# Layer norm of x plus adjacency times dropped-out x: partition quarters that hold columns in place of rows

## The chip, the core and the metric

The kernel runs on one core of a Trainium2 chip. The metric is the device time of one execution in microseconds, the median of three runs. A core has TensorE (matrix products), VectorE, ScalarE and GpSimd (element-wise work), SyncE (issues transfers here), and 16 DMA engines that carry bytes between the chip's main memory and the 128 partitions of the on-chip memory. In the profile they are PE (PEld is its weight loading), DVE, ACT, POOL and SP.

## What is computed

```python
def reference(x, adj, L0_gnn_u):          # x, u: 8192 x 64, adj: 8192 x 8192, all float32
    keep = (u >= 0.1).astype(x.dtype)
    x_drop = x * keep / (1.0 - 0.1)
    h = x + jnp.matmul(adj, x_drop)
    m = jnp.mean(h, axis=-1, keepdims=True)
    v = jnp.var(h, axis=-1, keepdims=True)
    return (h - m) / jnp.sqrt(v + 1e-5)
```

The adjacency is dense as far as the kernel knows: 268.4 MB, each element used once for 64 multiplications. TensorE sums over partitions, so it needs the adjacency with its columns (the summed index) on the partitions, while a row-wise load puts rows there. VectorE therefore transposes every piece in blocks of 32 x 32.

## The kernel before

The 8192 rows are worked in G = 4 groups of 2048, the columns in C = 8 chunks of 1024, so 32 chunk steps of 8.4 MB. A chunk comes in two halves of 4 MB, each into one of RING = 3 slots of `adj_in`. `adj_v` (L51) puts 8 consecutive rows on each partition, so a transfer (L166) has 128 x 8 pieces of 1024 elements (4 KB). SyncE issues them in order and waits with `wait_free` (L154) until the last turn of the slot's former half is done. The last two chunks come as 8 transfers of 2 MB (`load_piece`, L168).

VectorE turns each half by four transposes of 128 x 2048 (`turn`, L224), one for each quarter q of the columns, in the order of `turn_order`. A 32 x 32 transpose leaves a row's elements in the partition quarter (32 partitions) in which the row lay. So after it each of the four partition quarters holds other rows, and the same 32 columns stand on all four.

TensorE (`contract`, L348, with `product`, L339) then multiplies quarter by quarter: 32 rows of the array with 64 columns of weights (a 32 x 64 slice of the dropped-out x), and 512 columns of `adj_t` stream past. The four partition quarters r use four row tiles and four banks `acc[r]`; even and odd blocks k use the two column halves of the array, so eight such tiles exist. Since every partition quarter needs the same x, x_drop has to be replicated: `spread_step` (L326) multiplies it with a selection matrix, and ScalarE (`copy_spread`, L187) copies the result to `x_rep`, once per chunk, two chunks ahead.

At the end of a group ScalarE copies the sums out (`copy_sums`, L195), TensorE folds the two column halves and turns the result to rows (`fold_tiles`, L370), VectorE adds the residual (`add_residual`, L238), takes the row statistics (L249, L254, L258), and GpSimd takes the root, normalises and stores (L416, L428), then reloads `h` with the next group's x (L412). These steps lie between the turns of the next group. For the last group there is a shorter path: the last chunk's second half of the columns is multiplied half by half (`contract_last`, L361), and `last_rows_part` (L278) does three parts of the rows.

x and u come in 8 pieces of 256 KB each (`load_x`, L146), the first two pairs issued by ScalarE, six by GpSimd, four of them after a `drop` (L219) has freed the staging slot.

Of the kernel before, what the change touches and what calls it, by code (L numbers as in the profile page):

```python
# [25 lines left out]
def build(nc, x, adj, u, out):  # L26
    N, D = x.shape
    E = 2
    RE = 8
    G = 4  # L30
    ROWS = N // G
    TILES = ROWS // P
    KC = 1024
    C = N // KC
    CHUNKS = G * C
    BLOCKS = KC // (2 * B * E)
    CW = KC // (P * E)
    COLS = TILES * B
    HALVES = TILES // RE
    RING = 3  # L40
    SPAN = TILES * D
    TH = TILES // 2
    PIECE = CW * E * D
    STAGES = 4
    TURNS = Q * HALVES
    LC = CHUNKS - 1
    assert COLS == 512 and PIECE == 512 and SPAN == 2 * 512 and HALVES == 2 and TH == RE and BLOCKS == 2 * Q

    adj_v = adj.rearrange("(g i p e) k -> g i p e k", i=HALVES, p=P, e=RE)  # L51


    x_k = x.rearrange("(c w p e) d -> c p w (e d)", w=CW, p=P, e=E)
    u_k = u.rearrange("(c w p e) d -> c p w (e d)", w=CW, p=P, e=E)

    x_v = x.rearrange("(w p e) d -> p w (e d)", p=P, e=RE)
    out_v = out.rearrange("(w p e) d -> p w (e d)", p=P, e=RE)

    with ExitStack() as ctx:  # L60
# [8 lines left out]

        adj_in = sb("adj_in", [P, RING, RE, KC])  # L70
        adj_t = sb("adj_t", [P, Q, BLOCKS * COLS])
        x_drop = sb("x_drop", [P, C, PIECE])
        x_rep = sb("x_rep", [P, 2, Q, PIECE])
        sel = sb("sel", [P, P])
        fold = sb("fold", [P, D])
        sums = sb("sums", [P, TILES * P])

        x_in = sums[:, :].rearrange("p (i f) -> p i f", f=PIECE)
        h = sb("h", [P, SPAN])
        stats = sb("stats", [P, TILES, 6])  # L80
        mean_var = sb("mean_var", [P, TILES, 2])
        var_eps = sb("var_eps", [P, TILES])
        neg_half = sb("neg_half", [P, TILES])
        rstd = sb("rstd", [P, TILES])
        acc = [psum(f"acc{i}", [P, 512]) for i in range(Q)]
        spread = [psum(f"spread{i}", [P, 512]) for i in range(Q)]
        agg = spread[0:2]

        adj_loaded = [sem(f"adj_loaded{i}") for i in range(RING)]
        x_loaded = [sem(f"x_loaded{i}") for i in range(C)]  # L90
        h_loaded = sem("h_loaded")
        x_dropped = sem("x_dropped")
        spread_ready = sem("spread_ready")
        spread_copied = sem("spread_copied")
        turned = sem("turned")
        quarter_used = sem("quarter_used")
        sums_copied = sem("sums_copied")
        agg_ready = sem("agg_ready")
# [6 lines left out]
        row_ready = sem("row_ready")  # L105
        out_stored = sem("out_stored")
        last_used = sem("last_used")
        piece_loaded = [[sem(f"piece_loaded{n}_{i}") for i in range(2 * HALVES)] for n in range(2)]
        last_added = sem("last_added")
        last_agg = sem("last_agg")  # L110
        last_h = sem("last_h")
        last_stats = sem("last_stats")
        last_aggregated = sem("last_aggregated")
        last_var = sem("last_var")
        last_rstd = sem("last_rstd")
        last_centred = [sem(f"last_centred{i}") for i in range(2)]
        last_rows = [sem(f"last_rows{i}") for i in range(2)]

        LAST_PARTS = ((0, TH, 0), (TH, TH + TH // 2, 2), (TH + TH // 2, TILES, 3))
# [3 lines left out]


        TURN_ORDER = ((0, 0), (1, 0), (2, 0), (0, 1), (3, 0), (1, 1), (2, 1), (3, 1))

        HALF_ORDER = ((0, 0), (1, 0), (2, 0), (3, 0), (0, 1), (1, 1), (2, 1), (3, 1))

        PIECE_ORDER = ((0, 0), (1, 0), (0, 1), (1, 1), (2, 0), (3, 0), (2, 1), (3, 1))

        def turn_order(n):
            return PIECE_ORDER if n >= LC - 1 else HALF_ORDER if n == LC - 2 else TURN_ORDER

        def turns(n, q, i):

            return n * TURNS + turn_order(n).index((q, i)) + 1

        def tiles_h(b):
            return h[:, b * 512:(b + 1) * 512].rearrange("p (n d) -> p n d", d=D)

        def store_last(eng, b):
            eng.wait_ge(last_rows[b], b + 1)
            eng.dma_start(out_v[:, (G - 1) * HALVES + b, :], h[:, b * 512:(b + 1) * 512]).then_inc(last_stored[b], 16)
            eng.wait_ge(last_stored[b], 16)

        def load_x(eng, i):  # L146
            eng.dma_start(x_in[:, i % STAGES, :].rearrange("p (w f) -> p w f", w=CW), x_k[i]).then_inc(x_loaded[i], 16)  # L147
            eng.dma_start(x_drop[:, i, :].rearrange("p (w f) -> p w f", w=CW), u_k[i]).then_inc(x_loaded[i], 16)  # L148

        block = ctx.enter_context(nc.Block())  # L150

        @block.sync
        def _(sp):
            def wait_free(m):  # L154
                if m >= RING:
                    n, half = divmod(m - RING, HALVES)
                    sp.wait_ge(turned, turns(n, Q - 1, half))

            for g in range(G):
                for c in range(C):  # L160
                    if g * C + c == LC - 1:
                        break
                    for i in range(HALVES):
                        m = (g * C + c) * HALVES + i
                        wait_free(m)
                        sp.dma_start(adj_in[:, m % RING, :, :], adj_v[g, i, :, :, c * KC:(c + 1) * KC]).then_inc(adj_loaded[m % RING], 16)  # L166

            def load_piece(n, a, i):  # L168
                lo = a * (KC // 2)
                k = N - (CHUNKS - n) * KC + lo  # L170
                sp.dma_start(adj_in[:, (n * HALVES + i) % RING, :, lo:lo + KC // 2],
                             adj_v[G - 1, i, :, :, k:k + KC // 2]).then_inc(piece_loaded[n - LC + 1][a * HALVES + i], 16)

            for n in (LC - 1, LC):
                for a in range(2):
                    for i in range(HALVES):
                        if a == 0:
                            wait_free(n * HALVES + i)
                        load_piece(n, a, i)
            store_last(sp, 1)  # L180

        @block.scalar
        def _(act):
            load_x(act, 0)
            load_x(act, 1)

            def copy_spread(s):  # L187

                act.wait_ge(spread_ready, s + 1)
                if s >= 2:  # L190
                    act.wait_ge(quarter_used, (s - 1) * Q)
                for q in range(Q):
                    nc.scalar.activation(x_rep[:, s % 2, q, :], spread[q][:, :], COPY).then_inc(spread_copied, 1)  # L193

            def copy_sums(g):  # L195
                if g == G - 1:
                    act.wait_ge(quarter_used, LC * Q + E)
                    act.wait_ge(last_used, E)
                else:
                    act.wait_ge(quarter_used, (g + 1) * C * Q)  # L200
                if g > 0:
                    act.wait_ge(agg_ready, 2 * g)
                for q in range(Q):
                    dst = sums[:, :].rearrange("f (n q r) -> f q n r", q=Q, r=B)[:, q]
                    nc.scalar.activation(dst, acc[q][:, :].rearrange("f (n r) -> f n r", r=B), COPY).then_inc(sums_copied, 1)  # L205

            copy_spread(0)
            copy_spread(1)
            for g in range(G):
                for c in range(C):  # L210
                    if c == C - 1:
                        copy_sums(g)
                    if g * C + c + 2 < CHUNKS:
                        copy_spread(g * C + c + 2)
            store_last(act, 0)

        @block.vector
        def _(dve):
            def drop(i):  # L219
                dve.wait_ge(x_loaded[i], 32)  # L220
                nc.vector.scalar_tensor_tensor(out=x_drop[:, i, :], in0=x_drop[:, i, :], scalar=P_DROP,  # L221
                                               in1=x_in[:, i % STAGES, :], op0=ALU.is_ge, op1=ALU.mult).then_inc(x_dropped, 1)

            def turn(n, q, i):  # L224

                m = n * HALVES + i
                slot = m % RING
                if n >= LC - 1:
                    dve.wait_ge(piece_loaded[n - LC + 1][q // E * HALVES + i], 16)
                else:  # L230
                    dve.wait_ge(adj_loaded[slot], (m // RING + 1) * 16)
                if n > 0:
                    dve.wait_ge(quarter_used, (n - 1) * Q + q + 1)  # L233
# [12 lines left out]
            def row_stats(g, b):  # L246
                dve.wait_ge(h_ready, 2 * g + b + 1)
                for n in range(b * TH, (b + 1) * TH):
                    nc.vector.bn_stats(out=stats[:, n, :], in_=h[:, n * D:(n + 1) * D]).then_inc(stats_ready, 1)  # L249
# [237 lines left out]
```

## Time and profile before

| | |
|---|---|
| median of 3 runs | 717.76 us (717.59 to 719.01) |
| the profiled execution | 717.6 us, its span 715.5 us |
| busy in the span | PE 550.2, PEld 213.9, DVE 594.7, ACT 75.3, POOL 42.8 us |
| read and written | 274.73 MB and 2.10 MB |
| mean granted clock of TensorE | 0.912 of full speed |

The span runs from the first to the last instruction of the profiled execution; 2.1 us of its time lie around it. An engine's busy time is the union of its instructions. The DMA share is the mean busy share of the 16 DMA engines. "Idle before, releaser" is the time an engine stood still just ahead of an instruction, put down to what ended it. Matrix products are pipelined, so that the durations of single ones overlap.

### The profile page before, as it was taken

The numbers are of one execution on the slowest core, as the hardware profiler recorded it, in microseconds if no ns is written. First come the engines' busy times: TensorE is split into PE (matmuls) and PEld (weight loads), VectorE is DVE, ScalarE is ACT, GpSimd is POOL, SyncE is SP. The second block draws the span as 40 slices with busy tenths as digits, with TensorE's granted clock in tenths as the row PEclk, the third lists the DMA queues.
The fourth block names the chain that finished last, engine by engine and source line by source line (L and its number), as shares of the span: only waits on it lengthen the run. The fifth ranks groups of instructions, "written<-read, shape, count | busy, mean of one in ns | idle before, by whom it ended". The sixth has DMA issues, their size and how long they took to land.

```text
span 715.5 us, 18464 instructions
## 1 busy us (share of the span) xinstructions
PE 550.2 (77%) x8704; PEld 213.9 (30%) x8704; DVE 594.7 (83%) x415; ACT 75.3 (11%) x145; POOL 42.8 (6%) x48
## 2 busy tenths in 40 slices
PE   1196687987779798686878977787777988877974
PEld 0032223333224233232224333222232432323333
DVE  0496888898888989887879998887987898999886
ACT  1101111001121100111120111111012111001101
POOL 4001000000000000040000000021000000004002
PEclk9998899999999989898998999899898999989997
DMA  9999999999999999999999999999999999999970
GB/s 325 386 387 396 409 408 409 408 408 409 406 404 408 401 400 409 403 393 411 408 408 405 402 405 409 405 405 399 409 407 406 398 405 408 409 404 373 389 278 32
DMA packets 75163, 278.00 MB, mean 389 GB/s; under 512 B 1488, under 2 KB 3536, under 8 KB 75088
## 3 DMA queue, kind: packets, MB, share of 16 engines
q1 hardware_dynamic: 70864, 268.70, 95.0%
q0 software_dynamic: 1968, 6.82, 2.7%
q8 instruction: 68, 1.11, 0.6%
q10 hardware_dynamic: 2256, 1.31, 0.6%
q14 instruction: 7, 0.06, 0.0%
HBM read 274.73 MB, written 2.10 MB: 387 GB/s over the span
## 4 chain that ended last, share of the span: by engine, by line
DMA 66%; DVE 13%; PE 11%; issue 9%; DVEq 0%; ACTq 0%
DMA adj_in<-adj 62%; DVE adj_t L236 12%; PE acc L344 9%; DMA x_drop<-u 4%; PE spread L372 1%; PE spread L344 1%; DVE stats L286 0%; PE acc L372 0%; DVEq L233 0%; DVE mean_var L289 0%; DVE h L282 0%; DVE h L294 0%; DVE x_drop L221 0%; DVEq L60 0%; ACTq L147 0%
## 5 line engine op out<-in xcount | busy, mean ns | idle before, releaser
L236 DVE STREAM_TRANSPOSE adj_t<-adj_in 128x2048 f32<-128x2048 f32 x256 | 567.4, 2278 | 92.7 <-DMA adj_in<-adj 82.3
L344 PE MATMUL acc<-adj_t,x_rep 32*64 32x512 f32 (+1 forms) x8192 | 495.6, 638 | 127.1 <-DVE adj_t L236 127.1
L344 PEld LDWEIGHTS acc<-adj_t,x_rep 32*64 32x64 f32 x8192 | 186.1, 143 | 433.7 <-issue 269.1
L193 ACT ACTIVATE x_rep<-spread 128x512 f32<-128x512 f32 x128 | 66.2, 606 | 542.6 <-PE spread L336 542.6
L336 PE MATMUL spread<-x_drop,sel 32*128 32x512 f32 x256 | 38.4, 671 | 28.2 <-DVE x_drop L221 28.2
L418 POOL TENSOR_TENSOR rstd<-var_eps,neg_half 128x16 f32<-128x16 f32 x3 | 8.8, 2931 | 554.7 <-DVE var_eps L258 554.7
L336 PEld LDWEIGHTS spread<-x_drop,sel 32*128 32x128 f32 x256 | 10.4, 190 | 54.2 <-DVE x_drop L221 30.6
L221 DVE SCALAR_TENSOR_TENSOR x_drop<-x_drop,sums 128x512 f32<-128x512 f32 x8 | 5.3, 660 | 22.2 <-DMA x_drop<-u 22.2
L205 ACT ACTIVATE sums<-acc 128x512 f32<-128x512 f32 x16 | 8.3, 602 | 79.4 <-PE acc L344 50.9
L372 PEld LDWEIGHTS spread<-fold,sums 128*128 128x128 f32 x96 | 10.9, 192 | 2.4 <-issue 2.4
L372 PE MATMUL spread<-fold,sums 128*128 128x64 f32 x96 | 11.4, 276 | 0.0
L147 POOL DMA_DIRECT2D sums<-x x6 | 4.7, 784 | 41.3 <-DVE x_drop L221 40.6
L436 POOL TENSOR_TENSOR rstd<-var_eps,neg_half 128x4 f32<-128x4 f32 (+1 forms) x3 | 4.0, 1349 | 45.2 <-DVE var_eps L291 45.2
L249 DVE BATCH_NORM_STATS2 stats<-h 128x6 f32<-128x64 f32 x48 | 6.4, 206 | 0.0
L424 POOL TENSOR_TENSOR h<-h,rstd 128x1024 f32<-128x1024 f32 x3 | 5.7, 1904 | 0.4
L420 POOL TENSOR_TENSOR h<-h,mean_var 128x1024 f32<-128x1024 f32 x3 | 5.7, 1903 | 0.0
L148 POOL DMA_DIRECT2D x_drop<-u x6 | 4.5, 751 | 0.0
L413 POOL DMA_DIRECT2D h<-x x4 | 2.9, 724 | 25.2 <-DMA out<-h 25.2
L243 DVE SCALAR_TENSOR_TENSOR h<-spread,h 128x512 f32<-128x512 f32 x6 | 3.8, 667 | 0.0
L344 PE MATMUL spread<-adj_t,x_rep 32*64 32x256 f32 x128 | 3.8, 377 | 0.0
L372 PE MATMUL acc<-fold,sums 128*128 128x64 f32 x32 | 3.8, 276 | 0.0
L372 PEld LDWEIGHTS acc<-fold,sums 128*128 128x128 f32 x32 | 3.6, 192 | 0.4 <-issue 0.4
(23 smaller groups left out, 24.9 us busy)
## 6 DMA issues: line engine op xcount, KB each, us to landing
adj_in<-adj SPq DMA_DIRECT2D x60, 4096.0 KB, 18.7
adj_in<-adj SPq DMA_DIRECT2D x8, 2048.0 KB, 17.3
h<-x POOLq DMA_DIRECT2D x4, 512.0 KB, 8.2
sums<-x POOLq DMA_DIRECT2D x6, 256.0 KB, 6.7
x_drop<-u POOLq DMA_DIRECT2D x6, 256.0 KB, 7.7
out<-h POOLq DMA_DIRECT2D x3, 512.0 KB, 8.9
sums<-x ACTq DMA_DIRECT2D x2, 256.0 KB, 12.2
x_drop<-u ACTq DMA_DIRECT2D x2, 256.0 KB, 20.0
```

The costliest lines, as they stand in the source:

```text
L147: eng.dma_start(x_in[:, i % STAGES, :].rearrange("p (w f) -> p w f", w=CW), x_k[i]).then_inc(x_loaded[i], 16)
L193: nc.scalar.activation(x_rep[:, s % 2, q, :], spread[q][:, :], COPY).then_inc(spread_copied, 1)
L205: nc.scalar.activation(dst, acc[q][:, :].rearrange("f (n r) -> f n r", r=B), COPY).then_inc(sums_copied, 1)
L221: nc.vector.scalar_tensor_tensor(out=x_drop[:, i, :], in0=x_drop[:, i, :], scalar=P_DROP, in1=x_in[:, i % STAGES, :], op0=ALU.is_ge, op1=A ...
L236: nc.vector.transpose(dst[:, i], src[:, q // E, q % E]).then_inc(turned, 1)
L249: nc.vector.bn_stats(out=stats[:, n, :], in_=h[:, n * D:(n + 1) * D]).then_inc(stats_ready, 1)
L336: last = nc.tensor.matmul(spread[q][:, :], sel[part, :], x_drop[part, s % C, :], start=True, stop=True)
L344: return nc.tensor.matmul(bank[r][half * D:(half + 1) * D, dst_cols], x_rep[part, (g * C + c) % 2, kq, col:col + D], adj_t[part, q, k * CO ...
L372: last = nc.tensor.matmul(dst[:, k * D:(k + 1) * D], sums[:, n * P:(n + 1) * P], fold[:, :], start=True, stop=True)
L418: nc.gpsimd.tensor_tensor(rstd[:, :], var_eps[:, :], neg_half[:, :], ALU.pow).then_inc(rstd_ready, 1)
L420: nc.gpsimd.tensor_tensor(h_rows, h_rows, mean_var[:, :, 0:1].broadcast_to([P, TILES, D]), ALU.subtract).then_inc(centred, 1)
L424: nc.gpsimd.tensor_tensor(h_rows, h_rows, rstd[:, :].rearrange("p (n d) -> p n d", d=1).broadcast_to([P, TILES, D]), ALU.mult).then_inc(ro ...
```

## The change

The layout is turned round. The columns are cut into Q = 4 quarters of W = 2048, and a partition quarter now holds one column quarter. A slab is 32 rows with all their columns: 4 column quarters x 32 rows are the 128 partitions, each with 2048 elements (8 KB) of one row, 1 MB in all. A group is 128 rows, four slabs n; there are 64 groups and 256 slabs. `adj_in` is a ring of 12 slabs. The row order within a group takes 32 rows with a step of two from each quarter of the matrix, so that the fold leaves two neighbouring rows (`e`) of a partition side by side in `h`.

- SyncE: four transfers of x (512 KB, one partition quarter each), then one transfer per slab, with a wait on the turn of the slab twelve before; the last group in three cuts of the columns (`LAST_CUTS`), four transfers each; the last store.
- ScalarE: four transfers of u, one copy of 128 x 128 sums per group, the stores of all other rows, 64 KB each.
- VectorE: all eight drops first; then one transpose of 128 x 2048 per slab. A group's turns wait until TensorE has used the group two before. Residual, statistics and epsilon of eight groups (a part) at a time, between the turns of the next part; the residual is read from `x_sb`, which keeps all of x.
- TensorE: per group 64 products of 128 rows x 64 columns that stream 128 columns, alternately into the two column halves of one bank, and within them, at a quarter, the fold of the group before. `x_rep`, `sel` and the spreading are gone.
- GpSimd: root and normalising of each part of eight groups. It issues no transfers.

The diff's core (new lines; the old functions that fall away are those named above):

```diff
-    adj_v = adj.rearrange("(g i p e) k -> g i p e k", i=HALVES, p=P, e=RE)
+    W = N // Q
+    RING = 12
+    PART = 8
+    adj_v = adj.rearrange("(n j r e) (w c) -> j e n w r c", n=Q, r=B, e=E, w=Q)
+    x_v = x.rearrange("(n j s e) d -> n s j (e d)", n=Q, s=B, e=E)
+    out_v = out.rearrange("(n j s e) d -> j n s (e d)", n=Q, s=B, e=E)
+    PARTS = tuple((t * PART, (t + 1) * PART) for t in range(GROUPS // PART - 1)) + (
+        (LG - 7, LG - 3), (LG - 3, LG), (LG, LG + 1))
+    LAST_CUTS = ((0, W // 2), (W // 2, 3 * W // 4), (3 * W // 4, W))
...
+        adj_in = sb("adj_in", [P, RING, W])
+        adj_t = sb("adj_t", [P, 2, BLOCKS * P])
+        x_sb = sb("x_sb", [P, BLOCKS * D])
...
+        def load_x(eng, n):
+            eng.dma_start(x_sb[n * B:(n + 1) * B, :].rearrange("p (j f) -> p j f", f=E * D), x_v[n]).then_inc(x_loaded, 16)
...
+        def store_rows(eng, j, done):
+            lo = cols_of(2 * j).start
+            eng.dma_start(out_v[j], h[:, lo:lo + E * D]).then_inc(done, 16)
...
+            for n in (0, 1, 2, 3):
+                load_x(sp, n)
+            for m in range(LG):
+                for n in range(Q):
+                    i = m * Q + n
+                    if i >= RING:
+                        sp.wait_ge(turned, i - RING + 1)
+                    sp.dma_start(adj_in[:, i % RING, :], adj_v[m // E, m % E, n]).then_inc(adj_loaded[i % RING], 16)
+            for a, (lo, hi) in enumerate(LAST_CUTS):
+                for n in range(Q):
+                    i = LG * Q + n
+                    if a == 0:
+                        sp.wait_ge(turned, i - RING + 1)
+                    sp.dma_start(adj_in[:, i % RING, lo:hi], adj_v[LG // E, LG % E, n][:, :, lo:hi]).then_inc(last_loaded[a][n], 16)
...
+            def drop(i):
+                part = slice(i * XJ * E * D, (i + 1) * XJ * E * D)
+                if i == 0:
+                    dve.wait_ge(x_loaded, 2 * Q * 16)
+                nc.vector.scalar_tensor_tensor(out=x_drop[:, part], in0=x_drop[:, part], scalar=P_DROP, in1=x_sb[:, part],
+                                               op0=ALU.is_ge, op1=ALU.mult).then_inc(x_dropped, 1)
+            def turn(m, n, lo=0, hi=W):
+                src = adj_in[:, (m * Q + n) % RING, lo:hi].rearrange("p (j s e) -> p e j s", s=B, e=E)
+                dst = adj_t[:, m % 2, :].rearrange("p (j e n r) -> p n e j r", e=E, n=Q, r=B)
+                nc.vector.transpose(dst[:, n, :, lo // (B * E):hi // (B * E)], src).then_inc(turned, 1)
...
+            def product(m, k, start, stop):
+                half = k % 2
+                return nc.tensor.matmul(acc[m % 2][half * D:(half + 1) * D, 0:P], x_drop[:, k * D:(k + 1) * D],
+                                        adj_t[:, m % 2, k * P:(k + 1) * P], start=start, stop=stop)
...
+            def contract(m):
+                pe.wait_ge(turned, (m + 1) * Q)
+                if m >= 2:
+                    pe.wait_ge(sums_copied, m - 1)
```

## Rows read from the trace of the kernel before

**Rows 1.** The page's summary and its slices of the span.

```profile
PE 550.2 (77%) x8704; PEld 213.9 (30%) x8704; DVE 594.7 (83%) x415; ACT 75.3 (11%) x145; POOL 42.8 (6%) x48
...
DMA  9999999999999999999999999999999999999970
```

**Rows 2.** The page's DMA queues (packets, MB, share of 16 engines) and issues.

```profile
q1 hardware_dynamic: 70864, 268.70, 95.0%
...
q10 hardware_dynamic: 2256, 1.31, 0.6%
...
HBM read 274.73 MB, written 2.10 MB: 387 GB/s over the span
...
adj_in<-adj SPq DMA_DIRECT2D x60, 4096.0 KB, 18.7
...
h<-x POOLq DMA_DIRECT2D x4, 512.0 KB, 8.2
```

**Rows 3.** Stages: start:end, length, busy PE PEld DVE ACT POOL, clock, DMA share, GB/s.

```profile
100.00:200.00 100.00, 80.59 (x1272) 30.66 (x1280) 86.79 (x41) 10.32 (x20) 0.00 (x0) 0.91 1.02 408
...
40.00:660.00 620.00, 502.12 (x7872) 191.42 (x7864) 537.90 (x346) 65.77 (x128) 26.16 (x17) 0.91 1.02 404
...
684.00:688.00 4.00, 1.91 (x24) 0.77 (x32) 4.00 (x2) 0.00 (x0) 0.00 (x0) 0.72 1.05 386
...
692.00:715.50 23.50, 13.55 (x344) 10.00 (x328) 16.91 (x50) 2.06 (x4) 5.12 (x4) 0.80 0.10 37
```

**Rows 4.** Who waited for whom: us in total, times, longest.

```profile
PE acc L344 <- DVE adj_t L236: 127.1, 39, 6.8
DVE adj_t L236 <- DMA adj_in<-adj: 82.3, 36, 5.2
```

**Rows 5.** The page's chain that ended last, by engine.

```profile
DMA 66%; DVE 13%; PE 11%; issue 9%; DVEq 0%; ACTq 0%
```

**Rows 6.** Timeline of the first 40 us: start, length, engine, line.

```profile
14.01 0.69 DVE L221 SCALAR_TENSOR_TENSOR x_drop<-x_drop,sums 128x512 f32<-128x512 f32 x1 [14.01 <-DMA x_drop<-u]
...
19.12 2.31 DVE L236 STREAM_TRANSPOSE adj_t<-adj_in 128x2048 f32<-128x2048 f32 x1 [4.42 <-DMA adj_in<-adj]
```

**Rows 7.** Timeline of the last 20 us.

```profile
709.83 1.38 POOL L436 TENSOR_TENSOR rstd<-var_eps,neg_half 128x4 f32<-128x4 f32 x1 [0.51 <-DVE var_eps L291]
...
712.62 0.35 SPq L143 DMA_DIRECT2D out<-h  x1
```

**Rows 8.** Groups by line and shape: busy us, mean ns of one, idle before.

```profile
L236 DVE STREAM_TRANSPOSE adj_t<-adj_in 128x2048 f32<-128x2048 f32 x256 | 567.4, 2278 | 92.7 <-DMA adj_in<-adj 82.3 <-PE acc L344 10.3
...
L193 ACT ACTIVATE x_rep<-spread 128x512 f32<-128x512 f32 x128 | 66.2, 606 | 542.6 <-PE spread L336 542.6
L336 PE MATMUL spread<-x_drop,sel 32*128 32x512 f32 x256 | 38.4, 671 | 28.2 <-DVE x_drop L221 28.2
L372 PE MATMUL spread<-fold,sums 128*128 128x64 f32 x96 | 11.4, 276 | 0.0
...
L249 DVE BATCH_NORM_STATS2 stats<-h 128x6 f32<-128x64 f32 x48 | 6.4, 206 | 0.0
...
L221 DVE SCALAR_TENSOR_TENSOR x_drop<-x_drop,sums 128x512 f32<-128x512 f32 x8 | 5.3, 660 | 22.2 <-DMA x_drop<-u 22.2
...
L243 DVE SCALAR_TENSOR_TENSOR h<-spread,h 128x512 f32<-128x512 f32 x6 | 3.8, 667 | 0.0
...
L254 DVE BATCH_NORM_AGGREGATE mean_var<-stats 128x2 f32<-128x6 f32 x48 | 3.4, 151 | 0.0
...
L258 DVE TENSOR_SCALAR var_eps<-mean_var 128x16 f32<-128x16 f32 x3 | 0.4, 133 | 0.0
```

**Rows 9.** Timeline of TensorE within one quarter of a chunk.

```profile
220.38 5.83 PE L344 MATMUL acc<-adj_t,x_rep 32*64 32x512 f32 x104
220.86 0.18 PEld L344 LDWEIGHTS acc<-adj_t,x_rep 32*64 32x64 f32 x8 [0.25 <-issue]
221.29 0.18 PEld L344 LDWEIGHTS acc<-adj_t,x_rep 32*64 32x64 f32 x8 [0.25 <-issue]
```

More of the change, by code:

```diff
@@ L153, in _ @@
         def _(sp):
[L154 to L166, printed above, removed]
@@ L195, in copy_sums @@
[L195 to L205, printed above, removed]
@@ L207, in _, with copy_sums @@
[L207 to L215, printed above, removed]
+            def copy_sums(m):
+                act.wait_ge(group_used, m + 1)
+                if m >= 2:
+                    act.wait_ge(folded, m - 1)
+                nc.scalar.activation(sums[:, m % 2, :], acc[m % 2][:, 0:P], COPY).then_inc(sums_copied, 1)
@@ new lines, in store_part @@
+            def store_part(t):
+                lo, hi = PARTS[t]
+                act.wait_ge(rows_ready, t + 1)
+                for j in range(lo // E, hi // E):
+                    store_rows(act, j, out_stored[t % 2])
+            for n in (2, 3, 0, 1):
+                load_u(act, n)
+            for m in range(GROUPS):
+                copy_sums(m)
+                if m % PART == 5 and m > PART:
+                    store_part(m // PART - 1)
+            store_part(POOL_PARTS - 1)
+            act.wait_ge(last_rows, 3)
@@ L324, in _ @@
+            dve.wait_ge(group_used, LG - 1)
+            for a, (lo, hi) in enumerate(LAST_CUTS):
+                for n in range(Q):
+                    dve.wait_ge(last_loaded[a][n], 16)
+                    turn(LG, n, lo, hi)
+            for t in (POOL_PARTS, POOL_PARTS + 1):
+                add_residual(t)
+                row_stats(t, *PARTS[t])
+                aggregate_stats(t)
+                add_eps(t)
+                normalise_last(t)
         @block.tensor
         def _(pe):
-            def spread_step(s):
-                if s < C:
-                    pe.wait_ge(x_dropped, s + 1)
-                if s == 0:
-                    pe.wait_ge(const_ready, 2)
-                else:
-                    pe.wait_ge(spread_copied, s * Q)
-                for q in range(Q):
-                    part = slice(q * B, (q + 1) * B)
-                    last = nc.tensor.matmul(spread[q][:, :], sel[part, :], x_drop[part, s % C, :], start=True, stop=True)
-                last.then_inc(spread_ready, 1)
@@ L361, in contract_last @@
-            def contract_last(q, i):
-                pe.wait_ge(turned, turns(LC, q, i))
-                for k in range(BLOCKS):
-                    for r in range(Q):
-                        last = product(spread if i else acc, G - 1, C - 1, q, k, r, slice(0, COLS // 2),
-                                       slice(i * COLS // 2, (i + 1) * COLS // 2),
-                                       i == 1 and q == E and k < 2, q == Q - 1 and k >= BLOCKS - 2)
-                last.then_inc(last_used, 1)
@@ new lines, in fold_group @@
+            def fold_group(m):
+                t = part_of(m)
+                if m == 0:
+                    pe.wait_ge(const_ready, 1)
+                if m == PARTS[t][0] and t >= 2:
+                    pe.wait_ge(h_ready, t - 1)
+                k = m - PARTS[t][0]
+                pe.wait_ge(sums_copied, m + 1)
+                nc.tensor.matmul(agg[t % 2][:, k * D:(k + 1) * D], sums[:, m % 2, :], fold[:, :], start=True, stop=True).then_inc(folded, 1)
+            def contract(m):
+                pe.wait_ge(turned, (m + 1) * Q)
+                if m >= 2:
+                    pe.wait_ge(sums_copied, m - 1)
+                for k in range(BLOCKS):
+                    if m == 0 and k % (XJ * E) == 0:
+                        pe.wait_ge(x_dropped, k // (XJ * E) + 1)
+                    if m > 0 and k == BLOCKS // 4:
+                        fold_group(m - 1)
+                    last = product(m, k, k < 2, k >= BLOCKS - 2)
+                last.then_inc(group_used, 1)
@@ L410, in _ @@
+            for m in range(LG):
+                contract(m)
+            pe.wait_ge(sums_copied, LG - 1)
+            for a, (lo, hi) in enumerate(LAST_CUTS):
+                pe.wait_ge(turned, LG * Q + (a + 1) * Q)
+                for k in range(lo // B, hi // B):
+                    if k == BLOCKS // 4:
+                        fold_group(LG - 1)
+                    last = product(LG, k, k < 2, k >= BLOCKS - 2)
+            last.then_inc(group_used, 1)
+            fold_group(LG)
         @block.gpsimd
```

416 lines of the change are left out of this document (127 added, 289 removed).

## The prediction

> **What bounds the kernel now.** I read the page's summary and slices first, then the queue table, the table of stages, the waits, the costliest groups, and the timeline at both ends. The reader should see one thing in the slices: the DMA row is full from the first slice to the 38th while TensorE, VectorE and the others have gaps [rows 1]. The queue table gives the reason: 268.70 MB of the 274.73 MB read go over SyncE's queue, that is the adjacency [rows 2]. In the long middle (40 to 660 us) all 16 engines are busy (share 1.02), moving 404 GB/s, or 25.3 GB/s per engine; the best stage has 408 [rows 3]. VectorE is the second: 537.90 us busy of 620 there. It waits 82.3 us for adjacency transfers and TensorE waits 127.1 us for VectorE [rows 4], and in the chain DMA has 66%, VectorE 13%, TensorE 11% [rows 5]. The rest of the span is its ends: the first turn starts at 19.12 us [rows 6], and from 692 us on DMA is all but idle (share 0.10) while 23.5 us of products, folds and row statistics run [rows 3, 7]. So the adjacency's bytes over the rate of the engines that carry them set this time, and they will set the next one; what a change does to that rate counts before all else.
>
> **Part by part. The adjacency transfers.** Before, 60 transfers of 4 MB and 8 of 2 MB; the memory side of each is 1024 row pieces of 4 KB (128 partitions times 8 rows), the on-chip side starts with 128 partitions. After, 252 transfers of 1 MB and the last group's 12 smaller ones: the memory side is written `w r c`, that is 4 x 32 x 2048, since a quarter of the partitions holds a quarter of the columns; the on-chip side stays 128 x 2048. The pieces grow from 4 to 8 KB. Two things follow.
>
> First the piece. At 2 KB pieces (684 to 688 us) the 16 engines moved 386 GB/s, 2048 x 16 / 386 = 84.9 ns a piece; at 4 KB the best stage has 408 GB/s, 160.6 ns [rows 3]. So 2048 bytes more cost 75.7 ns, and I estimate 8 KB at 160.6 + 2 x 75.7 = 312 ns, or 26.3 GB/s per engine. The other bound is that nothing is gained: 25.3 GB/s, 324 ns.
>
> Second, and this decides: how many engines share a transfer. I take it that a transfer is dealt out by its outermost dimension on both sides. Before, this was 1024 and 128 in all that runs long, and 128 in the small ones, which 16 engines can share evenly, and the engines are all full. After, it is 4 on the memory side: four engines get 32 pieces each, twelve get none, and the next slab goes to the same four. No row of before has a transfer with an outer dimension under 128, so the trace neither shows nor excludes it; the bounds of the term are sharing by 4 and by 16. I take 4, because each of the four entries is whole on both sides (one column range, one partition quarter), while 16 would need both patterns to be cut inside their outer entry. Price: 64 groups x 4 slabs x 32 pieces = 8192 pieces for each of the four, x 312 ns = 2556 us (at 324 ns, 2654 us); by 16, 2048 pieces each, x 312 = 639 us (664).
>
> The Trainium skill (DMA: Bandwidth & Descriptors, on why a DMA increments its semaphore by 16) states it so: the engines used are the largest number up to 16 that divides the slowest dimension of both sides, and on the queues of SyncE and ScalarE they are the lowest-numbered ones. By that rule it is 4 here, always the same 4; no run here shows it yet.
>
> **x and u.** Before, 16 transfers of 256 KB, six pairs issued by GpSimd between drops. After, eight of 512 KB in pieces of 512 bytes, 32 partitions each (shared by 16), four on SyncE ahead of the first slab and four on ScalarE. The ScalarE queue of before carried 2048 such pieces and 128 of 2 KB: 0.6% of 16 x 715.5 us is 68.7 us, less 128 x 84.9 ns leaves 57.8 us, 28 ns a piece [rows 2]. 8192 pieces over 16 engines: 512 x 28 = 14.3 us in front of the stream. The residual loads go (4 x 512 KB, about 5 us of all engines [rows 2]), since x stays on chip. All eight drops now wait for the last of x and u: 8 x 0.66 = 5.3 us [rows 8] on VectorE ahead of the first turn, queued behind it all turns and thus TensorE; by then slabs lie ready and the ring of twelve goes on filling, so I cost it at nothing (5.3 us if the ring were full).
>
> **The spreading** (32 steps, 38.4 us of TensorE, 66.2 us of ScalarE) goes [rows 8]; TensorE is not the bound, so nothing is gained but the wait for it at the start. GpSimd's wait on stores and its reloads go too, likewise beside the stream.
>
> **Turns.** 256 again, less the last group's cut into three (12 small ones for 4), of the same 128 x 2048 and the same two-element read stride; 567.4 us in all, 2.22 us apart [rows 8]. Per group 4 x 2.22 = 8.9 us. The residual of 8 groups adds 0.67 + 8 x 0.133 + 8 x 0.071 + 0.13 = 2.4 us [rows 8]. With slabs 10 us apart this is idle time's work. A group needs `group_used` of the one two before; TensorE has long finished it.
>
> **Products.** Before 4096 products of 32 rows x 64 columns streaming 512 columns, each two instructions; at the full clock 8 instructions start every 0.43 us [rows 9]. After 4096 of 128 rows x 64 columns streaming 128: a quarter of the stream, four times the rows, the same work for the array provided the two column halves still run side by side. One instruction of 512 columns takes 0.43 us of streaming, so one of 128 takes 0.107; two per product, two side by side: 64 x 0.107 = 6.9 us per group. If the halves do not run together, 13.7 us. Under the forecast a group arrives each 4 x 9.98 = 40 us, so either hides. The fold of 128 x 128 (0.12 us an instruction [rows 8]) comes once a group, hidden as well.
>
> The Trainium skill (TensorEngine Tiling (Array Packing), tiling modes) lists two tiles of 128 x 64 for an undivided row side, which agrees with 6.9 us. The rows show side-by-side work only for 32-row tiles [rows 9].
>
> **Stores.** 32 of 64 KB, each again with an outer dimension of 4 (`n`): 128 pieces of 512 bytes, dealt to the same four engines: 1024 x 28 ns = 28.7 us in the stream. Bounds: 7.2 us if 16 share them; 0 is excluded, since the engines have no idle time.
>
> **The end.** Before, 715.5 - 692 = 23.5 us. After, behind the last landing: one turn of 512 columns (2.27 / 4, 0.6), 16 products (32 instructions at 0.107, 3.4 us if one by one, half of that side by side; I take 3.4, as TensorE comes out of idling: after its waits before, from 684 us, the granted clock was a mean of 0.72 of full [rows 3]), a copy 0.3, a fold 0.5, then for one group: residual 0.2, statistics 0.21 + 0.16, epsilon 0.17, root 1.2, scaling 0.2, store 2.5 [rows 7, 8], and some 1.0 for the hand-overs: 10.3 us.
>
> **Sum for the profiled execution:** 1.8 (start of the stream) + 14.3 + 2556 + 28.7 + 10.3 = 2611 us of span; 717.6 - 715.5 = 2.1 us lie around it (its 717.6 is 0.2 us below the median): 2613 us. With 324 ns a piece it is 2711; if a lone engine overlaps its pieces more, so that they cost 300 ns, 2515. The forecast's own range is 2500 to 2720.
>
> **Rivals.** (1) *All 16 engines share a slab, and the kernel is faster.* For it: every transfer seen so far fills 16 engines [rows 2, 3]. Against it: none of them begins with 4. Time: 1.8 + 14.3 + 639 + 7.2 + 10.3 + 2.1 = 675 us; at 324 ns 700 us; the middle is 680. VectorE (8.9 us a group, 9.2 with its residual) then stays just below the slab stream (9.98 us), so DMA remains the bound; the gain is the shorter end and start. This is the case in which the change brings what its parts promise. (2) *16 engines share, but the column halves do not run together over 128 rows*: TensorE becomes the bound once a group of 64 products takes more than 9.98 us; at 13.7 us it is 64 x 13.7 + 25 (start) + 10 = 912 us, and with weight loads laid bare (0.12 us against 0.107 an instruction [rows 8]) 1018 us. For it: no 128 x 64 product in the trace. Against it: halves run side by side over the same 32 rows now [rows 9]. (3) *The slabs are slower for another reason*, such as whole rows of 32 KB read in neighbouring pieces, or two quarters' worth of engines at work: anything from 720 to 1500 us. For it only that the pattern is new.
>
> **How the numbers follow.** Forecast 0.60, rival 1 0.31, rival 2 0.04, rival 3 0.05. A measurement of this kernel can tell 0.2% from no change, 716.3 to 719.2 us. Faster is rival 1: 0.31 less the little of it that could end near 717, so 0.30; same 0.01; slower 0.69. The time is that of the forecast, 2613 us. Forecast and rival 1 must both lie in the range for 8 in 10, so it reaches from 668 to 2720 us.
>
> **What would show it.** Forecast right: DMA share near 0.25 and some 105 GB/s through all slices; TensorE and VectorE in bursts with idle time put down to `adj_in<-adj`; slabs in steady state landing 10 us after each other. Rival 1: share 1.0, 410 to 425 GB/s, end of the stream near 662 us. Rival 2: VectorE waiting for TensorE (`group_used`), DMA share near 0.7. Each step has its own check: the piece (GB/s over the number of busy engines), the start (first turn near 23 us), the end (last slab's landing to the span's end, 10 us). What would make me wrong is above all that the dealing goes by something other than the outermost dimension.

## The result and the profile after

The changed kernel takes 2581.03 us (median of 4 runs, 2577.8 to 2581.88) against 718.38 us: 3.592 times as long, 95% interval 3.586 to 3.598. The forecast was 2613 us, by the case that each slab is carried by four DMA engines only.

The page of the kernel after, its summary, slices and queues, beside [rows 1, 2]:

```profile
PE 624.1 (24%) x8320; PEld 583.7 (23%) x8320; DVE 617.1 (24%) x424; ACT 19.1 (1%) x65; POOL 30.4 (1%) x34
...
DMA  4222222222222222222222222222222222222222
GB/s 139 107 107 107 107 107 106 107 107 107 107 107 107 107 106 106 107 107 107 106 107 107 107 107 106 107 107 107 107 106 107 107 107 107 107 107 107 106 107 87
...
q1 hardware_dynamic: 39140, 270.60, 25.1%
q10 hardware_dynamic: 8252, 4.13, 0.6%
...
DMA 95%; SPq 5%; issue 0%; DVE 0%; POOL 0%; POOLq 0%
```

The bytes are the same (270.60 MB on SyncE's queue for 268.70) and VectorE does about the work it did (617.1 us busy for 594.7); TensorE's goes from 550.2 to 624.1, its weight loads from 213.9 to 583.7. But the DMA row has fallen from 9 to 2 tenths and the rate from 404 to 107 GB/s. Since the row is a mean over 16 engines, a share of a quarter can mean that all rest three quarters of the time or that four are always at work. The queue line tells that the pieces were not slow: 25.1% of 16 x 2576 us is 10,345 us of piece time for 39,140 packets, of which 32,256 are slabs' 8 KB pieces. Even if all of that time went to the slabs' pieces, it would be 321 ns each, near the forecast's 312. So at any time four pieces were under way. Which engines carried them the line does not say; the experiments do.

VectorE's turns show the rhythm of the slabs (timeline of the kernel after; start, length, engine, line), beside [rows 6, 7]:

```profile
29.45 4.91 DVE L180 SCALAR_TENSOR_TENSOR x_drop<-x_drop,x_sb 128x512 f32<-128x512 f32 x8 [29.45 <-DMA x_drop<-u]
34.27 2.30 DVE L186 STREAM_TRANSPOSE adj_t<-adj_in 128x2048 f32<-128x2048 f32 x1
41.52 2.31 DVE L186 STREAM_TRANSPOSE adj_t<-adj_in 128x2048 f32<-128x2048 f32 x1 [4.95 <-DMA adj_in<-adj]
51.37 2.31 DVE L186 STREAM_TRANSPOSE adj_t<-adj_in 128x2048 f32<-128x2048 f32 x1 [7.53 <-DMA adj_in<-adj]
...
1013.57 2.31 DVE L186 STREAM_TRANSPOSE adj_t<-adj_in 128x2048 f32<-128x2048 f32 x1 [7.54 <-DMA adj_in<-adj]
1015.93 3.08 PEld L268 LDWEIGHTS acc<-adj_t,x_drop 128*64 128x64 f32 x32 [32.12 <-DVE adj_t L186]
1015.93 3.32 PE L268 MATMUL acc<-adj_t,x_drop 128*64 128x128 f32 x32 [31.88 <-DVE adj_t L186]
...
1019.55 5.46 PE L268 MATMUL acc<-adj_t,x_drop 128*64 128x128 f32 x96
...
1023.41 2.31 DVE L186 STREAM_TRANSPOSE adj_t<-adj_in 128x2048 f32<-128x2048 f32 x1 [7.54 <-DMA adj_in<-adj]
```

A slab lands every 9.85 us. VectorE works 2.31 us of it and waits 7.54; TensorE does a group in some 9 us and then waits 32. The table of waits puts it in one line each, where [rows 4] had 127.1 and 82.3 us:

```profile
PE acc L268 <- DVE adj_t L186: 1946.7, 66, 63.6
DVE adj_t L186 <- DMA adj_in<-adj: 1922.9, 263, 8.6
```

### The profile page after: what moved, and what is told of

Same layout as the page of the kernel before. It is cut to its first block, busy times and chain, and to the rows that moved or that the text cites. A ratio compares the mean times of both kernels' runs of the same rounds, so it can differ in the third digit from the quotient of the medians.

```text
span 2576.0 us, 17707 instructions
## 1 busy us (share of the span) xinstructions
PE 624.1 (24%) x8320; PEld 583.7 (23%) x8320; DVE 617.1 (24%) x424; ACT 19.1 (1%) x65; POOL 30.4 (1%) x34
## 3 DMA queue, kind: packets, MB, share of 16 engines
q1 hardware_dynamic: 39140, 270.60, 25.1%
## 4 chain that ended last, share of the span: by engine, by line
DMA 95%; SPq 5%; issue 0%; DVE 0%; POOL 0%; POOLq 0%
DMA adj_in<-adj 95%; SPq L136 3%; SPq L142 1%; SPq L115 0%; DVE adj_t L186 0%; POOL rstd L310 0%; POOLq L52 0%; DVE stats L200 0%; DVE mean_var L207 0%; DVE h L218 0%; DVE h L194 0%; DVE var_eps L212 0%
## 5 line engine op out<-in xcount | busy, mean ns | idle before, releaser
L268 PE MATMUL acc<-adj_t,x_drop 128*64 128x128 f32 x8192 | 595.3, 315 | 1946.7 <-DVE adj_t L186 1946.7
L186 DVE STREAM_TRANSPOSE adj_t<-adj_in 128x2048 f32<-128x2048 f32 (+2 forms) x264 | 593.2, 2247 | 1922.9 <-DMA adj_in<-adj 1922.9
L268 PEld LDWEIGHTS acc<-adj_t,x_drop 128*64 128x64 f32 x8192 | 556.6, 163 | 1968.3 <-DVE adj_t L186 1951.8
L310 POOL TENSOR_TENSOR rstd<-var_eps,neg_half 128x8 f32<-128x8 f32 (+3 forms) x10 | 13.9, 1391 | 2540.3 <-DVE var_eps L212 2540.3
L279 PE MATMUL agg<-fold,sums 128*128 128x64 f32 x128 | 37.6, 389 | 0.5 <-ACT sums L153 0.5
L153 ACT ACTIVATE sums<-acc 128x128 f32<-128x128 f32 x64 | 17.8, 278 | 2543.6 <-PE acc L268 2543.6
L279 PEld LDWEIGHTS agg<-fold,sums 128*128 128x128 f32 x128 | 27.1, 265 | 19.0 <-issue 19.0
L317 POOL TENSOR_TENSOR h<-h,mean_var 128x512 f32<-128x512 f32 (+1 forms) x8 | 8.0, 994 | 0.0
L321 POOL TENSOR_TENSOR h<-h,rstd 128x512 f32<-128x512 f32 (+1 forms) x8 | 7.9, 990 | 1.2
L194 DVE SCALAR_TENSOR_TENSOR h<-agg,x_sb 128x512 f32<-128x512 f32 (+3 forms) x10 | 5.5, 550 | 1.9 <-PE agg L279 1.9
```

The lines of the kernel that those rows point to most:

```text
L153: nc.scalar.activation(sums[:, m % 2, :], acc[m % 2][:, 0:P], COPY).then_inc(sums_copied, 1)
L186: nc.vector.transpose(dst[:, n, :, lo // (B * E):hi // (B * E)], src).then_inc(turned, 1)
L194: nc.vector.scalar_tensor_tensor(out=h[:, part_cols(t)], in0=bank, scalar=1.0 / (1.0 - P_DROP), in1=x_sb[:, lo * D:hi * D], op0=ALU.mult, ...
L268: return nc.tensor.matmul(acc[m % 2][half * D:(half + 1) * D, 0:P], x_drop[:, k * D:(k + 1) * D], adj_t[:, m % 2, k * P:(k + 1) * P], star ...
L279: nc.tensor.matmul(agg[t % 2][:, k * D:(k + 1) * D], sums[:, m % 2, :], fold[:, :], start=True, stop=True).then_inc(folded, 1)
L310: nc.gpsimd.tensor_tensor(rstd[:, tiles], var_eps[:, tiles], neg_half[:, tiles], ALU.pow).then_inc(rstd_ready, 1)
```

## The experiments

**The outermost count, alone.** Theory: a transfer is dealt out by its outermost dimension. Rival: the slabs' memory addresses, or pieces of 8 KB, are slow. Three kernels keep pieces and bytes and change only how the 128 pieces of a slab are written, as 2 x 64, 8 x 16 or 16 x 8 in place of 4 x 32. Other rows then stand together in a slab, so these kernels do not compute the reference. In the diffs of this section `...` marks what is left out, among it the same change to the last group's transfers and waits:

```diff
-    adj_v = adj.rearrange("(n j r e) (w c) -> j e n w r c", n=Q, r=B, e=E, w=Q)
+    adj_v = adj.rearrange("(a m r) (w c) -> m w a r c", a=8, r=16, w=Q)    # or 2 and 64, 16 and 8
...
-                    sp.dma_start(adj_in[:, i % RING, :], adj_v[m // E, m % E, n]).then_inc(adj_loaded[i % RING], 16)
+                    sp.dma_start(adj_in[:, i % RING, :], adj_v[m, n]).then_inc(adj_loaded[i % RING], 16)
...
```

> As outer8, with 2 x 64 x 2048 (the output isn't the reference's). Theory: 2 engines, DMA share 0.125, 53 GB/s, a slab every 19.7 us, 5050 us for the slabs and about 5100 us in all. Rival (addresses): about 2580 us. A rival by which 4 is a floor that any odd pattern falls to: 2580 us too.

> The slab's memory side is 8 x 16 x 2048 in place of 4 x 32 x 2048: 128 pieces of 8 KB as before, over the whole run the same 268 MB, but other rows stand together in a slab, so the output isn't the reference's. Theory (a transfer is dealt out by its outermost dimension): 8 engines, DMA share 0.5, about 213 GB/s, a slab every 4.93 us, 256 x 4.93 = 1262 us for the slabs and 1315 us in all. Rival (the memory addresses of whole rows, or of 8 KB pieces, are slow): as after, about 2580 us, with share 0.25 or with longer pieces.

> As outer8, with 16 x 8 x 2048 (the output isn't the reference's). Theory: 16 engines, DMA share 1.0, a slab every 2.47 us if the 309 ns a piece hold with all engines busy, 632 us for the slabs. The stores keep their outer 4 and lie on four of the engines, so those carry 28 us more: 690 to 710 us in all. Rival (addresses or pieces): still near 2580 us.

Measured: 5093.5 us with 2, 1356.6 us with 8, 1050.9 us with 16, one run each. The slices of the three pages (in the order 2, 8, 16; DMA share, then GB/s):

```profile
DMA  2111111111111111111111111111111111111111
GB/s 79 53 54 54 53 53 53 53 54 53 54 54 53 54 53 53 54 53 54 53 53 54 53 54 53 54 54 53 54 53 54 53 53 54 53 53 54 53 54 50
```

```profile
DMA  7555555555555555555555555555555555555542
GB/s 185 138 149 179 208 214 213 209 213 211 213 213 214 211 209 213 213 213 208 210 213 214 213 212 213 213 214 207 212 213 213 214 208 212 213 214 213 208 194 97
```

```profile
DMA  9999999999999999999999999999999999999993
GB/s 237 220 221 225 229 227 227 229 236 257 270 256 277 265 272 263 260 251 247 263 324 325 297 306 280 280 274 291 284 255 270 262 286 309 307 283 286 292 262 113
```

The share is 2, 4 (after), 8 and 16 sixteenths, and up to 8 the rate settles at 26.7 GB/s times the count: 53, 107, 213. The dealing is shown. By the Trainium skill (DMA: Bandwidth & Descriptors, on why a DMA increments its semaphore by 16) the engines used are the largest number up to 16 that divides both sides' slowest dimension; the shares measured here agree. But 16 broke the expectation of 690 to 710 us: all engines are busy and move 220 to 325 GB/s in place of 421. So there is a second cost. The four engines of after do not meet it (107 GB/s from the second slice on), but the eight of outer8 do at first: their share is 5 tenths throughout, yet the slices after the first have 138, 149 and 179 GB/s before they settle at 213. That is part of why outer8 ended 41.6 us above the 1315 expected.

**Which engines.**

```diff
-                for n in range(Q):                      # SyncE, all slabs
+                for n in range(0, Q, 2):                # SyncE, the even ones
...
+            def odd_slabs(m):                           # ScalarE, three groups ahead of copy_sums
+                for n in (1, 3):
+                    i = m * Q + n
+                    if i >= RING:
+                        act.wait_ge(turned, i - RING + 1)
+                    act.dma_start(adj_in[:, i % RING, :], adj_v[m // E, m % E, n]).then_inc(adj_loaded[i % RING], 16)
```

> The slabs are those of after (outer 4); SyncE issues the even ones and ScalarE the odd ones, on its own queue. Theory, in the form that the four engines are always the same, whatever queue: nothing is gained, DMA share 0.25 and about 2580 us. Rival (each queue has four engines of its own, or the queue and not the engines is the limit): share 0.5 and about 1320 us.

Measured: 2671.4 us. The stage 100 to 600 us (length, busy PE PEld DVE ACT POOL, clock, DMA share, GB/s):

```profile
100.00:600.00 500.00, 123.42 (x1646) 115.66 (x1648) 117.70 (x68) 3.33 (x12) 3.73 (x3) 0.62 0.25 106
```

The share stays at 0.25: both queues use the same four engines. Nothing is gained. This single run is 90 us slower than after, and the table of waits has two lines for it:

```profile
PE agg L290 <- ACT sums L153: 262.7, 8, 44.9
...
DVE adj_t L197 <- PE acc L279: 79.1, 6, 14.4
```

TensorE's fold waited 262.7 us for ScalarE's copies of the sums, where after has 0.5 us, and VectorE 79.1 us for TensorE. ScalarE now issues and waits for slabs between its copies, which is the likely reason; an order that spares the copies was not tried.

**The piece.**

```diff
-                    sp.dma_start(adj_in[:, i % RING, :], adj_v[m // E, m % E, n]).then_inc(adj_loaded[i % RING], 16)
+                    for lo in (0, W // 2):
+                        sp.dma_start(adj_in[:, i % RING, lo:lo + W // 2], adj_v[m // E, m % E, n][:, :, lo:lo + W // 2]).then_inc(adj_loaded[i % RING], 16)
...
```

> After, with each slab as two transfers of 128 partitions x 1024 (outer 4 as in after): pieces of 4 KB in place of 8 KB, nothing else. Theory: four engines as in after, a piece costs 160 ns by the estimate of the prediction, so a slab 64 x 160 = 10.2 us: 2690 us against 2581. If the piece size costs nothing: 2581.

Measured: 2611.1 us, between the two expectations (2690 and 2581) and nearer to the one by which the piece costs nothing. Turns of that kernel:

```profile
1003.70 2.31 DVE L187 STREAM_TRANSPOSE adj_t<-adj_in 128x2048 f32<-128x2048 f32 x1 [7.87 <-DMA adj_in<-adj]
1013.69 2.31 DVE L187 STREAM_TRANSPOSE adj_t<-adj_in 128x2048 f32<-128x2048 f32 x1 [7.67 <-DMA adj_in<-adj]
```

A slab takes 9.98 us: 64 pieces of 156.0 ns, against 32 of 307.8 in after. With four engines at work, what a piece costs beyond its bytes is 2 x 156.0 - 307.8 = 4.2 ns, where the forecast's 312 rests on 9 ns.

**All 16 engines, the same bytes to the same places.** Each slab in four transfers, one per partition quarter, so that both sides start with 32:

```diff
-                    sp.dma_start(adj_in[:, i % RING, :], adj_v[m // E, m % E, n]).then_inc(adj_loaded[i % RING], 16)
+                    for w in range(Q):
+                        sp.dma_start(adj_in[w * B:(w + 1) * B, i % RING, :], adj_v[m // E, m % E, n, w]).then_inc(adj_loaded[i % RING], 16)
...
-                    dve.wait_ge(adj_loaded[i % RING], (i // RING + 1) * 16)
+                    dve.wait_ge(adj_loaded[i % RING], (i // RING + 1) * 16 * Q)
...
```

> Each slab comes as four transfers of 32 partitions x 2048 (one column quarter each): the very same bytes, pieces and places as after, with an outermost dimension of 32 on both sides; 1020 + 48 issues. Theory (dealt out by the outermost dimension): 16 engines, share 1.0, 690 to 710 us, the higher end if the stores, still with outer 4, hold up four of the engines; SyncE's issues, 4 x 0.54 = 2.2 us a slab, stay just below the 2.47 us of a slab. Rival (addresses of whole rows): no better than 2500 us. Rival 2 of the prediction (the column halves of TensorE not side by side) would give 900 us or more.

Measured: 1140.3 us (four runs, 1117.9 to 1189.4), 1.56 to 1.66 times the 717.7 us of before. So undoing the outer 4 takes 56% off, which again is the dealing; yet it is 430 us above the 690 to 710 expected. Its stage 100 to 600 us:

```profile
100.00:600.00 500.00, 264.34 (x3500) 246.81 (x3496) 253.71 (x161) 7.48 (x27) 11.12 (x9) 0.76 1.02 227
```

All 16 engines are busy for 227 GB/s, 14.2 each: a piece of 8 KB takes 577 ns where one of four engines needs 308. VectorE still waits 464.0 us for slabs; it isn't the bound, nor is TensorE.

One rival is SyncE, which now issues 1008 transfers in place of 252; the page puts 91% of the chain that ended last on its queue. Its issue table:

```profile
adj_in<-adj SPq DMA_DIRECT2D x1008, 256.0 KB, 31.2
```

A transfer lands 31.2 us after its issue though one is done every 1.1 us, so nearly 30 lie queued: the engines have work in hand, and SyncE is held up by them. Besides, outer16 is as slow with 252 issues, and there SyncE itself waits 513.8 us for free slots. So the issuing is not what holds the rate down.

**The stores**, on top of q16:

```diff
-                for j in range(lo // E, hi // E):
-                    store_rows(act, j, out_stored[t % 2])
+                for n in range(Q):
+                    act.dma_start(out_q[n][:, lo // E:hi // E, :], h[n * B:(n + 1) * B, part_cols(t)].rearrange("p (j f) -> p j f", f=E * D)).then_inc(out_stored[t % 2], 16)
```

> q16, and the stores of each part of eight groups as four transfers of 32 partitions x 4 x 512 bytes, dealt to 16 engines, in place of four of 128 partitions with outer 4. Theory: the four engines lose 1024 x 27 ns = 27.6 us of work and all get 6.9 us, so 15 to 21 us less than q16: 675 to 690 us. If the stores had been hidden in q16 (the twelve slots of the ring absorbing them), no difference.

Measured: 1083.9 us (five runs, 1065.1 to 1142.3), 1.48 to 1.59 times before. The median is 56 us lower than q16's, the expected sign, but the ranges overlap, so neither the gain nor its size is settled. Both lie so far from the expected 675 to 710 that the second cost had to be found first.

**TensorE's column halves.**

```diff
+                half = 1 if k == 1 else 0
-                    last = product(m, k, k < 2, k >= BLOCKS - 2)
+                    last = product(m, k, k < 2, k == BLOCKS - 1 or k == 1)
```

> q16 with all products but one per group put into one column half of the array (the sums are then wrong in their halves). If the halves run side by side in q16, TensorE now needs 128 x 0.107 = 13.7 us for a group against 10 us of its slabs and becomes the bound: 64 x 13.7 = 877 us and some 35 for the ends, 910 us. If they never ran side by side, the time is that of q16.

Measured: 1126.2 us, within the range of q16, since for most of the run the slabs are slower than either pace of TensorE. (The fold adds both halves, so no product is lost.) The time tells nothing, but the busy time does; the pages of q16 and of q16_half:

```profile
PE 618.2 (55%) x8320; PEld 577.8 (52%) x8320; DVE 615.7 (55%) x424; ACT 19.0 (2%) x65; POOL 30.4 (3%) x34
```

```profile
PE 954.7 (85%) x8320; PEld 929.7 (83%) x8320; DVE 608.5 (54%) x424; ACT 19.1 (2%) x65; POOL 30.4 (3%) x34
```

954.7 / 8320 = 0.115 us an instruction at a mean granted clock of 0.968 of full: one after the other. In after, 96 instructions took 5.46 us, 0.057 each. The halves do run side by side over 128 rows.

**What slows 16 engines.** New theories. P: it is the reach of a transfer on the on-chip side; the engines write to 32 partitions in step and get in each other's way. H: it is the memory side (16 engines with pieces of 8 KB, or the addresses of whole-row slabs). First, slabs that begin with 128 on both sides:

```diff
-    adj_v = adj.rearrange("(n j r e) (w c) -> j e n w r c", n=Q, r=B, e=E, w=Q)
+    adj_v = adj.rearrange("(m p e) (w c) -> m e w p c", p=P, e=E, w=Q)
```

> After, with slabs of 128 rows x one column quarter, so that both sides start with 128: still 128 pieces of 8 KB, 64 KB apart in memory (the output isn't the reference's). q16 showed all 16 engines busy and yet a piece at 526 ns in the mean in place of 309. Theory P (16 engines got in each other's way because a transfer of 32 partitions reaches only one half of the on-chip memory's entrances, or, in outer16, because neighbouring engines wrote to neighbouring partitions in step): here the transfer covers all partitions and is dealt as before's were, so a piece costs 309 to 315 ns, above 400 GB/s, and 675 to 705 us in all, the stores on four engines making the difference. Theory H (pieces of 8 KB with 16 engines are too much for the memory side): about 1100 us again.

Measured: 688.0 us in one run, against 717.8 of before. Its slices:

```profile
DMA  9999999999999999999999999999999999999971
GB/s 247 398 421 420 421 419 419 420 420 418 422 420 420 422 420 419 420 420 420 419 421 420 420 419 421 420 419 421 420 420 419 421 421 420 420 421 420 400 296 36
```

16 engines with 8 KB pieces do 420 GB/s, so the piece isn't the trouble. This kernel computes something else, so it is no version to keep; it shows what the rest of the change is worth (4%) once the slabs come at full rate. Then the same pieces, from the same addresses, to the same places, in four transfers:

```diff
-                    sp.dma_start(adj_in[:, i % RING, :], adj_v[m // E, m % E, n]).then_inc(adj_loaded[i % RING], 16)
+                    for w in range(Q):
+                        sp.dma_start(adj_in[w * B:(w + 1) * B, i % RING, :], adj_v[m // E, m % E, n][w * B:(w + 1) * B]).then_inc(adj_loaded[i % RING], 16)
```

> outer128 with each slab as four transfers of 32 partitions (32 rows of the same column quarter each) in place of one of 128: the same pieces of 8 KB from the same memory addresses into the same places (the output isn't the reference's, as in outer128). Theory P (it is the reach of a transfer on the on-chip side: 32 partitions in step by all engines): as slow as q16, a piece above 450 ns, 950 to 1150 us. Theory H (it is the memory addresses of q16's slabs, four pieces of the same row): as fast as outer128, 309 to 315 ns a piece, 690 us. If SyncE's four issues a slab were a limit of their own: 256 x 4 x 0.54 = 553 us, below either.

Measured: 1131.2 us. Its slices:

```profile
GB/s 239 220 222 221 222 225 229 228 231 233 234 242 235 231 230 230 236 232 229 229 231 256 257 267 260 251 253 253 245 240 234 241 238 237 257 331 370 344 284 125
```

This is q16 again, though no slab holds a whole row. The set of addresses falls as a cause for these kernels; cutting 128 partitions into transfers of 32 is enough to lose 443 us. For outer16 it is not excluded: there the 16 entries of a slab lie 16 MB apart (512 rows of 32 KB), and its memory side was not varied alone. Last, two ways to mix the partition halves, both from q16_st (addresses as in q16):

```diff
-                    for w in range(Q):
+                    for w in (0, 2, 1, 3):              # q16_alt
...
-                    for w in range(Q):
+                    for w in (0, 1):                    # q16_2q; (2, 3) are issued by ScalarE
```

> q16_st with the four transfers of a slab in the order of quarters 0, 2, 1, 3 in place of 0, 1, 2, 3, on the same queue. The same bytes from the same memory addresses. Theory P: transfers for the lower and the upper 64 partitions now alternate, so that engines that are one transfer apart use different entrances: clearly faster than q16_st, between 700 and 950 us. Theory H (memory side): the same 1080 us.

> q16_st with quarters 0 and 1 of each slab issued by SyncE and quarters 2 and 3 by ScalarE, on its own queue, so that each engine has work for both halves of the partitions at any time. Theory P: the entrances are evenly loaded: 680 to 800 us. Theory H: 1080 us.

Measured: q16_alt 975.4 us (897.3 to 1037.2), q16_2q 1066.2 us (1054.8 to 1074.0), 1.25 to 1.45 and 1.47 to 1.50 times before. The slices of q16_alt's slowest run, then those of q16_2q's fastest:

```profile
GB/s 241 237 237 239 239 239 242 246 254 252 250 253 247 248 249 247 250 241 246 242 243 255 247 246 247 244 243 253 248 253 286 303 355 363 368 379 402 369 330 129
```

```profile
GB/s 232 270 280 283 290 286 281 281 288 291 267 227 266 264 275 267 229 270 272 272 264 224 255 271 275 263 234 283 289 283 266 251 270 288 287 271 243 270 232 73
```

Only the order of the four transfers differs from q16_st, and the range lies wholly below that of q16_st (1065.1 to 1142.3), which speaks for P. In its last fifth the rate climbs to 402 GB/s with nothing changed in the program, as if engines that had been in step had slipped apart. But it averages far from full and misses P's 700 to 950 us by 25. q16_2q has 270 to 291 GB/s in its second to tenth slices, where q16_st has 220 to 231, so mixing the halves does help at once; but it never climbs (it even dips to 224), and P, which had it at 680 to 800, misses by over 250 us. P in its simple form (mix the halves and all is well) is refuted. H fares no better: it has no part for the order, and q16_alt's runs all lie under its 1080.

The Trainium skill (SBUF — State Buffer, on the DMA port swizzle) has 16 ports, of which partitions 0 to 63 reach eight and 64 to 127 the others, so that a transfer of 32 partitions sees eight. An estimate from that is eight times the 26.7 GB/s of an engine, 214, near the 220 GB/s at which q16, split128 and outer16 all begin. It is no ceiling for a stream of such transfers: the rates above reach 370 and 402 GB/s.

In outer16 each transfer reaches all partitions and still began at 220 GB/s; if each engine has one of its 16 entries there, that is eight neighbouring partitions, and on the page's map engines in step would meet on half of the ports. By the same map the four of after, in step, would meet in pairs too, and they ran at 107 GB/s. Neither this nor what keeps engines in step was measured by itself. So shown is: in q16 and split128 cutting the slab into transfers of 32 partitions costs it, not the piece size, not the set of addresses and not SyncE's issuing. Open is: by which rule the engines collide, and how a slab with columns on partition quarters could be loaded at 420 GB/s. None of the kernels that compute the reference beats the kernel before.

## Why the prediction was right, and where it missed

The deciding step, dealing by the outermost dimension and so four engines for each slab, held: share 0.25, and 2, 8 and 16 follow. The sum against its own span, term by term:

| term | forecast | measured |
|---|---|---|
| to the start of the slab stream | 1.8 + 14.3 = 16.1 | 21.8 (41.52 - 2 x 9.85) |
| 256 slabs | 2556 | 2521.6 (256 x 9.85) |
| stores, and the last group's small pieces | 28.7 | 22.2 (what remains) |
| last landing to the end | 10.3 | 10.4 (2576.0 - 2565.64) |
| span | 2611 | 2576.0 |

**The slabs** were mis-sized: "I estimate 8 KB at 160.6 + 2 x 75.7 = 312 ns". A piece cost 307.8 ns here. The estimate was drawn from stages of before in which 16 engines work at once, and for those it is good: outer128 had 2.49 us a slab, 311 ns. What it left out is that four engines alone are a little faster, 156.0 ns for 4 KB in piece4k against 160.6 with 16. That is most of the 34 us by which this term is off.

**The start** was mis-sized: a 512-byte piece was put at 28 ns. The stage table of after:

```profile
0.00:16.00 16.00, 0.00 (x0) 0.00 (x0) 0.00 (x0) 1.28 (x1) 0.88 (x8) 1.00 1.02 239
16.00:34.00 18.00, 0.00 (x0) 0.00 (x0) 4.55 (x8) 0.00 (x0) 0.00 (x0) 1.00 0.33 104
```

239 GB/s with all engines busy is 34 ns a piece, and the last of u landed at 29.45 us rather than 16 to 18. The share of 0.33 behind 16 us fits with four engines on which the rest of u takes turns with the first slabs. The first turn came at 34.27 us, forecast near 23. It cost little because, as forecast, the ring fills meanwhile: the slabs' own rhythm starts 5.7 us later.

**The turns and the end** came near the forecast: 2.31 us for an isolated turn, 10.4 us behind the last landing. The **products** ran with the halves side by side as assumed, but a group's took 8.8 us rather than 6.9: at a mean granted clock of 0.63 of full, the first 32 instructions after 32 us of waiting took 0.104 us each and the next 96 took 0.057. It was hidden behind the slabs.

**Rival 1** was priced at 675 to 700 us under the condition "all 16 engines share a slab". The price was right where the transfers also span all partitions (688.0), but the condition was wrong: q16 and outer16 share a slab over all 16 and take 1140 and 1051 us. The forecast had no case for engines that are all busy and yet slow each other; as rival 3 it had 0.05 for "another reason". **Rival 2** fell: the halves run side by side (0.057 us an instruction, 0.115 when q16_half keeps them to one half).

## What to carry to other kernels

Read a transfer's two access patterns before its size: in these runs the outermost count on either side decided how many engines carried it, and a rearrangement that put a 4 in front took the rate down by a factor of four (404 to 107 GB/s), which the many transfers in flight did not mend. A DMA share of exactly 2, 4 or 8 sixteenths at the usual time a piece is the sign of it. Spreading over all engines isn't enough either: the transfers that ran at full rate began with the 128 partitions on both sides. Read GB/s beside the DMA share, as busy engines at half the rate look like a full row of nines.

## What the runs showed of the hardware

- With 2, 4 and 8 engines the rate was 53, 107 and 213 GB/s, 26.7 times their number, though 8 began at 138. With 16 it was 420 where both sides began with 128 partitions; at first it was 220 to 240 with transfers of 32 partitions on one queue, or of 16 x 8, and 270 to 290 with those on two queues.
- That lower rate is no steady state: within one run it rose from 217 to 331 GB/s (q16), from 220 to 370 (split128) and from 237 to 402 (q16_alt), with the same code. The runs of one such kernel differ by 2 to 16%, those of before by 0.3%.
- The queues of SyncE and ScalarE share their engines: with slabs of outer 4 the DMA share is 0.25 with one and with both.
- A float32 product over 128 rows and 64 columns that streams 128 columns starts an instruction every 0.057 us when the column halves alternate (after, its steady part), and every 0.115 us in one half (q16_half, mean granted clock 0.968).
